# Transformer layer on 8 cores: order of two weight loads, and routing columns in the experts' weight tile

## The diff under test

Two things are changed. In GpSimd's stream the eight V loads of pair 1 now stand ahead of the four Q loads of head 1. In the last stage, the 8 columns of the routing weights are laid beside the 256 columns of experts 0 to 3 in the weight tile faT, which is 520 columns wide in place of 512: a tile of queries is multiplied in two groups of 16 matmuls, 264 columns (routing and four experts) into the first PSUM bank of sc[2] and 256 columns (the other four) into the second, in place of a group of 8 columns and one of 512. The masked product on DVE reads both banks. The load of the routing weights of their own is gone, and the tiles behind faT in SBUF lie 256 bytes higher.

```diff
-        h_bank = sc[2][:, 0:512]
-        r_bank = sc[2][:, 512:512 + NE]
+        h_low = sc[2][:, 0:HA]
+        h_high = sc[2][:, 512:768]
+        h_both = sc[2][:].rearrange("p (a x) -> p a x", a=2)[:, :, 0:256]
+        r_bank = sc[2][:, 256:HA]
...
                 for dc in range(DC):
-                    mm = pe.matmul(r_bank, gT[:, i % 2, dc, :], wrT[:, dc, :],
+                    mm = pe.matmul(h_low, gT[:, i % 2, dc, :], faT[:, dc, 0:HA],
                                    start=(dc == 0), stop=(dc == DC-1))
                 mm.then_inc(r_mm, 1)
                 for dc in range(DC):
-                    mm = pe.matmul(h_bank, gT[:, i % 2, dc, :], faT[:, dc, :],
+                    mm = pe.matmul(h_high, gT[:, i % 2, dc, :], faT[:, dc, HA:EW],
                                    start=(dc == 0), stop=(dc == DC-1))
                 mm.then_inc(h_mm, 1)
...
-                dve.tensor_tensor(hm[:], h_bank.rearrange("p (e r) -> p e r", e=NE),
-                                  maskw[:].unsqueeze(2).broadcast_to([128, NE, RK]), op=ALU.mult).then_inc(h_ev, 1)
+                dve.tensor_tensor(hm[:].rearrange("p (a e) r -> p a e r", a=2),
+                                  h_both.rearrange("p a (e r) -> p a e r", e=NE // 2),
+                                  maskw[:].rearrange("p (a e) -> p a e", a=2).unsqueeze(3).broadcast_to(
+                                      [128, 2, NE // 2, RK]), op=ALU.mult).then_inc(h_ev, 1)
...
                 if t == 10:
                     load_first(2)
-                    pool.dma_start(out=wrT[:].rearrange("p c e -> p (c e)"), in_=wr_d).then_inc(wr_ld, 16)
+            for q in range(8):
+                load_v(1, q)
             for q in range(4):
                 load_qk(3, q)
-            for q in range(8):
-                load_v(1, q)
```

More of the change, by code:

```diff
@@ L21 @@
 ER = 512
+EW = ER + NE
+HA = ER // 2 + NE
 INVSQ = float(1.0 / np.sqrt(128.0))
@@ L167, in build_program @@
     wo_d = nc.dram_tensor("wo", [NH * 128, D], F32, kind="ExternalInput").ap()
-    fa_d = nc.dram_tensor("fa", [128, DC * ER], F32, kind="ExternalInput").ap()
+    fa_d = nc.dram_tensor("fa", [128, DC * EW], F32, kind="ExternalInput").ap()
     fb_d = nc.dram_tensor("fb", [128, 4 * D], F32, kind="ExternalInput").ap()
-    wr_d = nc.dram_tensor("wr", [128, DC * NE], F32, kind="ExternalInput").ap()
     br_d = nc.dram_tensor("br", [128, NE], F32, kind="ExternalInput").ap()
-    fab_d = nc.dram_tensor("fab", [128, DC * ER], BF16).ap()
+    fab_d = nc.dram_tensor("fab", [128, DC * EW], BF16).ap()
     fbb_d = nc.dram_tensor("fbb", [128, 4 * D], BF16).ap()
@@ L184, in build_program @@
         br_ld = sem("br_ld")
-        wr_ld = sem("wr_ld")
         x_q = [sem(f"x_q{i}") for i in range(4)]
@@ L247, in region @@
             return at
-        at_xn = region(64 * KB)
+        at_xn = region(64 * KB + 256)
         at_wo = region(64 * KB)
@@ L259, in build_program @@
         zin = put("zin", [128, 2, NH, 256], BF16, at_xn)
-        faT = put("faT", [128, DC, ER], BF16, at_xn + 16 * KB)
-        fbB = put("fbB", [128, 4, D], BF16, at_xn + 32 * KB)
+        faT = put("faT", [128, DC, EW], BF16, at_xn + 16 * KB)
+        fbB = put("fbB", [128, 4, D], BF16, at_xn + 32 * KB + 256)
         woT = put("woT", [128, NH, D], BF16, at_wo)
@@ L279, in build_program @@
         xt = [put(f"xt{i}", [128, D], F32, at) for i, at in enumerate(
-            (at_qkv[0] + 8 * KB, at_qkv[0], at_xn + 48 * KB, at_xn + 56 * KB, at_w + 12 * KB, at_p))]
+            (at_qkv[0] + 8 * KB, at_qkv[0], at_xn + 48 * KB + 256, at_xn + 56 * KB + 256, at_w + 12 * KB, at_p))]
         def p_rows(seq):
@@ L307, in build_program @@
         maskU = const("maskU", [128, 128], BF16, 256)
-        wrT = const("wrT", [128, DC, NE], BF16, 256)
         br_sb = const("br_sb", [128, NE], F32, 32)
@@ L449, in experts_in @@
                 if i == 0:
-                    pe.wait_ge(wr_ld, 16)
                     pe.wait_ge(fa_ld, 128)
@@ L842, in load_wo @@
                 if 56 <= i < 88:
-                    c = (i - 56) // 2 * 512
-                    dst, src = (fbb_d, fb_d) if i % 2 else (fab_d, fa_d)
-                    pool.dma_start(out=dst[:, c:c+512], in_=src[:, c:c+512]).then_inc(f_cast, 16)
+                    w, dst, src = (512, fbb_d, fb_d) if i % 2 else (EW, fab_d, fa_d)
+                    c = (i - 56) // 2 * w
+                    pool.dma_start(out=dst[:, c:c+w], in_=src[:, c:c+w]).then_inc(f_cast, 16)
                     return
@@ L997, in load_fa @@
                 sp.dma_start(out=faT[:, 2*q:2*q+2, :].rearrange("p c e -> p (c e)"),
-                             in_=fab_d[:, 1024*q:1024*q+1024]).then_inc(fa_ld, 16)
+                             in_=fab_d[:, 2*EW*q:2*EW*q+2*EW]).then_inc(fa_ld, 16)
             def load_fb(q):
@@ L1086 @@
     br = np.asarray(L0_ffn_br, dtype=np.float32).reshape(1, NE)
+    fa = fa.transpose(2, 1, 0)
+    wr = wr.transpose(2, 1, 0)
+    half = ER // 2
     shared = {
@@ L1091 @@
         "wo": np.ascontiguousarray(wo.transpose(0, 2, 1).reshape(NH * 128, D)),
-        "fa": np.ascontiguousarray(fa.transpose(2, 1, 0).reshape(128, DC * ER)),
+        "fa": np.ascontiguousarray(np.concatenate([fa[:, :, :half], wr, fa[:, :, half:]], axis=2).reshape(128, DC * EW)),
         "fb": np.ascontiguousarray(fb.transpose(1, 3, 0, 2).reshape(128, 4 * D)),
-        "wr": np.ascontiguousarray(wr.transpose(2, 1, 0).reshape(128, DC * NE)),
         "br": np.ascontiguousarray(np.broadcast_to(br, (128, NE))),
```

## What the kernel has to compute

```python
n = layernorm(x)
q, k, v = n @ W_Q[h].T, n @ W_K[h].T, n @ W_V[h].T       # per head
p = softmax(causal(q @ k.T / sqrt(128)))
x = x + sum over h of (p @ v) @ W_O[h].T

n = layernorm(x)
probs = softmax(n @ Wr.T + br)                           # 8 columns
e, w = argmax(probs), max(probs)
hh = n @ A[e].T for all 8 experts                        # 8 x 64 = 512 columns
x = x + w * (hh[e] @ B[e].T) / 64
```

## Where the time went without the edit

| | |
|---|---|
| time, median of 3 runs | 1369.19 us (1366.75 to 1370.59) |
| profiled execution, its time and the slowest core's span | 1364.33 us, 1362.8 us (core 7) |
| spans of the eight cores | 1352.9 to 1362.8 us |
| PE busy | 1296.0 us, 95% |
| DVE, ACT, POOL busy | 56%, 42%, 19% |
| idle of PE at the V unit's wait on its weights, cores 0, 2, 4, 7 | 9.6, 12.1, 8.5, 11.0 us |
| L457, routing matmuls of 8 columns, x256 | 8.7 us busy from 1000 us on |
| L461, expert matmuls of 512 columns, x256 | 57.8 us busy from 1000 us on |

### Profiler output for the unedited kernel

How to read it: one execution, slowest core, us unless ns; L and a number is a source line. 1 busy time by engine, 2 the same in 40 slices (tenths; PEclk the granted TensorE clock), 3 DMA queues, 4 the chain that set the end, 5 groups by cost and what they waited for, 6 DMA issues and landing times.

```text
span 1362.8 us, 26133 instructions; the slowest of 8 cores (1352.9 to 1362.8 us)
## 1 busy us (share of the span) xinstructions
PE 1296.0 (95%) x8256; PEld 760.9 (56%) x8256; DVE 759.6 (56%) x1600; ACT 575.1 (42%) x1218; POOL 252.2 (19%) x523
## 2 busy tenths in 40 slices
PE   2896999999999999999999999998799999999998
PEld 2663666666666666666666654665444444444443
DVE  5742555555556555555555557555665444444445
ACT  2542555555555555555555556555442101101010
POOL 2212112121221212112111101100002213323122
PEclk9997999999999999999999999999999999999999
DMA  8915899898999998899898968955877978876853
GB/s 249 291 34 75 123 147 125 131 143 123 140 125 143 137 134 131 137 133 131 135 136 126 142 102 140 141 102 115 169 151 157 143 152 161 135 172 116 152 124 139
DMA packets 396148, 189.47 MB, mean 139 GB/s; under 512 B 329680, under 2 KB 379600, under 8 KB 393968
## 3 DMA queue, kind: packets, MB, share of 16 engines
q1 hardware_dynamic: 345920, 114.74, 49.1%
q0 software_dynamic: 50096, 73.07, 33.2%
HBM read 121.18 MB, written 28.84 MB: 110 GB/s over the span
## 4 chain that ended last, share of the span: by engine, by line
PE 84%; DMA 7%; DVE 3%; issue 2%; ACT 2%; POOL 1%; SPq 0%; DVEq 0%; ACTq 0%; POOLq 0%
PE acc L382 30%; PE acc L371 15%; PE sc L444 13%; PE sc L402 8%; PE acc L419 8%; PE sc L461 4%; PE acc L481 2%; PE sc L481 2%; DMA pT<-pbig 2%; DMA gT<-gb 2%; DMA xst<-x 2%; DVE negm L576 1%; ACT pbig L744 1%; PE sc L406 1%; DMA wqk<-wk 1%
## 5 line engine op out<-in xcount | busy, mean ns | idle before, releaser
L382 PE MATMUL acc<-xnT,wqk 128*128 128x512 bf16 x2048 | 467.2, 382 | 2.9 <-DMA wqk<-wk 2.9
L576 DVE TENSOR_REDUCE negm<-sc 128x1 f32<-128x1024 f32 (+7 forms) x256 | 241.7, 985 | 177.7 <-PE sc L402 155.1
L382 PEld LDWEIGHTS acc<-xnT,wqk 128*128 128x128 bf16 x2048 | 196.6, 99 | 224.6 <-issue 9.7
L371 PE MATMUL acc<-wvp,xnT 128*128 128x256 bf16 x2048 | 249.2, 276 | 11.1 <-DMA wvp<-wv 11.0
L744 ACT ACTIVATE pbig<-sc,nmx 128x1024 bf16<-128x1024 f32 (+7 forms) x256 | 234.8, 924 | 35.8 <-DVE nmx L579 35.6
L371 PEld LDWEIGHTS acc<-wvp,xnT 128*128 128x128 bf16 x2048 | 196.5, 99 | 42.3 <-issue 15.2
L444 PE MATMUL sc<-woT,zin 128*128 128x512 bf16 x900 | 204.0, 379 | 0.0
L402 PE MATMUL sc<-kT,qT 128*128 128x512 bf16 (+3 forms) x640 | 161.5, 350 | 12.9 <-ACT pbig L744 10.9
L715 ACT ACTIVATE vs<-acc 128x256 bf16<-128x256 f32 x128 | 49.1, 384 | 238.8 <-PE acc L371 238.5
L444 PEld LDWEIGHTS sc<-woT,zin 128*128 128x128 bf16 x900 | 87.8, 98 | 105.4 <-issue 0.3
L419 PE MATMUL acc<-pT,vs 128*128 128x256 bf16 x1024 | 133.5, 274 | 6.7 <-DMA pT<-pbig 3.8
(11 more groups left out here) (81 smaller groups left out, 1098.9 us busy)
## 6 DMA issues: line engine op xcount, KB each, us to landing
xst<-x SPq DMA_DIRECT2D x15, 1024.0 KB, 17.1
out<-xt POOLq DMA_DIRECT2D x60, 256.0 KB, 4.0
xt<-x POOLq DMA_DIRECT2D x52, 256.0 KB, 11.8
woT<-wo POOLq DMA_DIRECT2D x64, 128.0 KB, 5.2
wqk<-wq POOLq DMA_DIRECT2D x60, 128.0 KB, 4.0
zd<-zs SPq DMA_DIRECT2D x120, 64.0 KB, 2.5
wvp<-wv POOLq DMA_DIRECT2D x56, 128.0 KB, 3.5
wqk<-wk POOLq DMA_DIRECT2D x56, 128.0 KB, 4.0
```

Of the source, the lines that this page charges most:

```text
L371: mm = pe.matmul(acc[b][:, 0:256], xnT[:, j, dc, c:c+128], wvp[pair % 2][:, dc, :], start=(dc == 0), stop=(dc == DC-1))
L382: mm = pe.matmul(acc[b][:, 0:512], wqk[:, n % 3, dc, :], xnT[:, j, dc, :], start=(dc == 0), stop=(dc == DC-1))
L576: then_own(dve.tensor_reduce(negm[:, r, c:c+1], sc[n % 3][:, 0:min(1024, keys - 1024 * c)], axis=AX.X, op=ALU.max, negate=True))
```

## Forecast, written ahead of the run

The prediction took TensorE, busy for 95% of the span, to bound both changed stretches. Its terms summed as 1369.2 - 13.4 (stop and restart) - 4.5 (expert stage) = 1351.3 us, range 1346 to 1358.

## On the chip

The edit saved 1.4% of the run time.

The kernel took 1349.04 us (median of 5 executions, the lowest 1348.55) where it had taken 1369.19: the ratio to the kernel before is 0.9855, 95% interval 0.9833 to 0.9877, or 17 to 23 us less. 1351.3 us was predicted, with a range of 1346 to 1358. In some executions of every kernel but one here, the cores of a die ran at a lower granted clock and the time was longer (1424.0 and 1477.91 us in two of these five): the medians count them, the ratios and the means of several executions do not.

A forecast was written before the change was run, and what follows sets the result against it.

The forecast's parts named there:

- The stop and its slow restart: Head 0, V unit of pair 1: the 11.0 us idle wait and 2.4 us of slow matmuls after it go, 13.4 us.
- softmax waits: After the removed stop in head 0: part of the gain may come back as these, since ScalarE caught up there; no size.
- The tile of the last stage: Expert stage: a tile takes 3.55 us instead of 3.85, giving 4.5 us over the fifteen tiles where TensorE sets the pace.
- The way to slower: Expert stage: weight loads show fully between half-width matmuls, 256 more of 98 ns, 25 us, time 1374.5 us; chance of slower 0.02.
- The routing chain: Expert stage: routing gets its logits 1.3 us later, but ends before its mask is needed.
- the sum: Whole kernel: 13.4 us from head 0 and 4.5 us from the expert stage off 1369.2 us, leaving 1351.3 us.

## Afterwards

### Why the prediction was right

**The main cause.** The kernel is about 20 us (1.45%) faster, and about two thirds of that come from moving eight loads of V weights ahead of four loads of Q weights in GpSimd's stream. With that alone the kernel took 0.9903 of its time, 13.3 us less. The Q loads wait until K units have freed their slot, near 105 us; the V loads have a buffer of their own and need no such wait, but stood behind it in program order, so that TensorE idled 8.5 to 12.1 us, core by core, at the first V unit of pair 1. It is the wait that mattered, and not the Q loads themselves: with the V loads issued first but still behind that wait, TensorE idled 7.6 us on the mean core, where it had been 10.25, and the ratio was 0.9964. The other part of the change, the routing columns in the experts' weight tile, alone gave a ratio of 0.9951. The product of the two parts, 0.9903 x 0.9951 = 0.9854, agrees with the measured 0.9855; as each ratio is known to 0.3% only, this shows no large interplay of the parts and does not exclude a small one.

**The stop and its slow restart were sized right.** The prediction put 11.0 us to the wait of core 7 and 2.4 to the restart, 13.4 in all; the stretch became 13.53 us shorter on that core (21.07 to 7.54) and 12.6 on the mean of eight. The 2.4 us came out right with two small slips in them that cancel: the V unit's 3.57 us, from first start to last end, were set against 1.75 us, the distance from one group's start to the next, where the like figure after the change is 1.91; and the scores between the V and the K unit, which ran 0.15 us longer at the low clock, were left out. The weights were assumed to land some 10 us after their issue, as they had (7.5 to 10.1 us); they took 3.4 to 7.2, and were early by 12 us. That the restart costs time is seen by the granted clock of core 7 in three stretches, before and then after (stretch: us, busy time and count of PE, weight loads, DVE, ACT, GpSimd, the granted clock, DMA share, GB/s):

```profile
109.00:120.00 11.00, 1.08 (x5) 0.42 (x5) 2.51 (x3) 0.00 (x0) 2.56 (x5) 0.66 0.96 115
120.00:126.00 6.00, 4.81 (x21) 3.04 (x22) 0.42 (x1) 1.14 (x2) 0.00 (x0) 0.50 0.02 4
126.00:132.00 6.00, 6.00 (x39) 3.58 (x38) 3.33 (x6) 2.68 (x8) 1.06 (x2) 0.99 0.58 66
```

```profile
109.00:120.00 11.00, 10.81 (x71) 6.74 (x72) 6.85 (x13) 5.33 (x12) 1.06 (x2) 1.00 0.54 61
120.00:126.00 6.00, 6.00 (x40) 3.56 (x39) 4.25 (x9) 3.46 (x9) 1.12 (x2) 1.00 1.00 137
```

After 11 us of idling TensorE worked at 0.50 of its clock, 1.2 GHz, and came back to 2.4 within the next stretch. With the V loads first but behind the wait, where the idling was 7.6 us on the mean core, the restart still cost the same 2.3 us (9.9 us of delay less 7.6 of idling; before, 12.6 less 10.25). From core to core it was 1.5 to 3.1 us. The Trainium skill, "TensorE: Matmul & The Clock Gate", section "What's actually happening", says that a throttled array is the default and that activity releases it; the rows agree.

**Nothing took the place of the stop.** The prediction feared that softmax waits would return, as ScalarE had caught up during the stop. They did not: the K unit of head 1 started 1.9 us after the V unit, all cores then needed the same 7.54 us, and heads 1 to 11 took 57.43 us each on nearly every core before and after. On core 7, the waits of the score matmuls on ScalarE's softmax came to 9.8 us where they had been 10.9. The shift ran through the whole attention unchanged. A give-back of some 2 us in heads 12 to 15 can be neither shown nor excluded: up to the first routing they took 239.9 us on the mean core before and 241.9 after, but 244.7 with the loads moved alone and 241.6 with the V loads still late, and single cores differ by several us.

**The tile of the last stage.** Predicted: 3.85 us for routing and experts become 3.55, with the tile in which ScalarE sets the pace gaining nothing. Measured: 3.55 us, the distance from tile to tile 21.34 to 21.04 us, first to last tile 294.66 to 290.35 us on cores without a wait on a transfer, and tile 13 to 14 unchanged at 9.50 us. There, the time saved turned into a longer wait for the masked product. TensorE on core 7, before and after:

```profile
1330.43 0.55 PE L457 MATMUL sc<-wrT,gT 128*128 128x8 bf16 x16
...
1338.30 0.38 PE L468 MATMUL sc<-idb,hm 128*128 128x128 bf16 x4 [1.26 <-DVE hm L640]
...
1339.93 0.54 PE L457 MATMUL sc<-wrT,gT 128*128 128x8 bf16 x16 [0.38 <-DVE hmT L647]
```

```profile
1309.09 1.96 PE L457 MATMUL sc<-faT,gT 128*128 128x264 bf16 x16
...
1316.96 0.38 PE L468 MATMUL sc<-idb,hm 128*128 128x128 bf16 x4 [1.57 <-DVE hm L640]
...
1318.59 1.96 PE L457 MATMUL sc<-faT,gT 128*128 128x264 bf16 x16 [0.38 <-DVE hmT L649]
```

Columns streamed and weight loads are the same in number before and after, 16 x 520 columns and 32 loads a tile. What went is a least time that a matmul with its weight load takes however few columns it has: a group of 16 with 8 columns took 0.40 us, 25 ns each, though by the 3.45 us of the 512-column group 8 columns are some 3.4 ns (an estimate); the same 8 columns added to a group of 256 cost 1.80 - 1.75 = 0.05 us for all 16. Each of these matmuls has a weight load beside it, and in the trace of before the loads of this group start 25 ns apart too, so the rows do not tell which of the two sets the 25 ns. "TensorE: Matmul & The Clock Gate" of the Trainium skill, section "Wait — 56ns, not 53.3ns?", says that the distance of two matmuls is N / 2.4 GHz plus about 2.5 ns and never under about 25 ns. An estimate from that page is 16 x (25 + 215.8) = 3.85 us before and 16 x (112.5 + 109.2) = 3.55 after; the trace agrees with both.

**The way to slower did not occur.** It was that weight loads show fully between matmuls of half the width, 98 ns each and 25 us in all. The group of 256 columns took 1.75 us for 16, 109 ns each, with a 98 ns load beside each: the loads hide. A row of the trace of before spoke against it already, the weight loads of the 8-column group on core 7:

```profile
1155.99 0.67 PEld L457 LDWEIGHTS sc<-wrT,gT 128*128 128x128 bf16 x16
```

Sixteen loads in 0.67 us, where 16 x 98 ns are 1.57 us: here the loads overlap, so the 98 ns of one are not what it costs.

**The routing chain.** The prediction had the logits 1.3 us later and the mask still ready before it is needed. In a tile in the middle VectorE took up the logits 0.4 us later (2.07 us after the start of the first group, before 1.67), since it had been at its statistics until then anyway; in the last two tiles 1.2 us. That the mask would still be early failed by a little. VectorE on core 7, the mask and the masked product of one tile, before and after:

```profile
1159.39 0.29 DVE L633 TENSOR_SCALAR maskw<-msk,mtop,wsc 128x8 f32<-128x8 f32 x1
1160.47 0.69 DVE L640 TENSOR_TENSOR hm<-sc,maskw 128x512 bf16<-128x512 f32 x1 [0.79 <-PE sc L461]
```

```profile
1140.94 0.29 DVE L633 TENSOR_SCALAR maskw<-msk,mtop,wsc 128x8 f32<-128x8 f32 x1
1141.33 0.69 DVE L640 TENSOR_TENSOR hm<-sc,maskw 128x512 bf16<-128x512 f32 x1
```

Before, the mask was there 0.54 us ahead of the end of the expert matmuls (1160.22), and the product waited for them; after, it comes 0.18 us behind their end (1141.05), and the product follows the mask. It still starts earlier than it did, 3.99 us after the first group's start in place of 4.26, and TensorE turns its result at 7.00 us only. So nothing hung on this step.

**The rest of the difference.** Predicted were 17.9 us, the medians differ by 20.2. The mean of the cores' spans fell by 17.9 us, from 1360.9 (19 executions, taken later, beside the experiments) to 1343.0 us (3); the slowest core's by 20.3, from 1367.6 to 1347.2. So the sum, made from the rows of one core, gave the mean core, and the 2.4 us on top are a narrower spread of the cores: the slowest stood 6.7 us above the mean before and 4.2 after. That the removed wait, which differed from core to core, explains the narrower spread is not shown, as with the loads moved alone the slowest core was still 6.0 us above the mean. With three executions after the change and an interval of 17 to 23 us, it may be chance.

### What to carry to other kernels

A stream of loads is only as early as its first wait: look in the profile for a DMA issuer that idles long while a consumer soon after waits for a load further down the same stream, and move what has a free buffer ahead of the wait. Count the restart of TensorE with a stop of this length (here 2.3 us on the mean core, on 7.6 us of idling as on 10.3). And fold a matmul group of a few columns into a neighbour that loads the same tiles onto the array: here its cost went from 0.40 us to 0.05. Then look at who reads the narrow group's result, as it comes later: here the mask went from early to last.

### What the runs showed of the hardware that was not expected

The cores run the same program with strikingly equal times where nothing waits on a transfer: a head took 57.43 us and a tile 21.04 us, to 0.01 us, on nearly all cores of all runs, with all eight cores at a granted clock of 1.00 in these stretches. The cores of one profiled execution still differ by 9 to 16 us, and the difference arises elsewhere: in the intake, at the stop of head 0, in heads 12 to 15, in the first tiles of the last stage and at its end. One wait on a transfer shows how. On core 5 after the change, a stop of 2.46 us for a transposed tile was followed by a first group at nearly half the speed, with a granted clock of 0.60 from 1057 to 1061 us:

```profile
1037.32 1.96 PE L457 MATMUL sc<-faT,gT 128*128 128x264 bf16 x16
...
1057.52 3.46 PE L457 MATMUL sc<-faT,gT 128*128 128x264 bf16 x16 [2.46 <-DMA gT<-gb]
```

From that tile to the next it took 22.71 us where 21.04 is usual: 1.7 us more for 2.5 of idling. Such a price is not fixed. On four other cores of the same execution, the same wait was 1.3 to 1.7 us long and the next distance the usual 21.03; with the order of the loads alone, a wait of 1.94 us was followed by 1.7 us more and one of 2.91 us by 2.8 more. So a stop can cost nothing beyond itself, or its own length again.
